# FP4 rounding in 16 GpSimd steps, row selection on ScalarE and VectorE, xqT transposed later, scales read later

**Profile.** The page is one execution under the profiler, slowest core; times in us unless marked ns, Lnnn a source line. Parts: engine busy times, 40 slices in busy tenths (PEclk is TensorE's granted clock), DMA queues, the critical chain, the costliest instruction groups (busy, mean ns, idle before and its releaser), DMA issues.

```text
span 418.2 us, 7544 instructions; the slowest of 8 cores (409.4 to 418.2 us)
## 1 busy us (share of the span) xinstructions
PE 360.2 (86%) x2947; PEld 246.6 (59%) x2947; DVE 250.1 (60%) x388; ACT 226.9 (54%) x537; POOL 241.1 (58%) x185
## 2 busy tenths in 40 slices
PE   0299699979999999979988679978998999998995
PEld 0256566657776555666854456644665676665673
DVE  4336766774546587785555855662758647676333
ACT  1446476843637565766536355733667546656530
POOL 4670166674538746172189998991009991899100
PEclk9999759965859999999999969996999999999998
DMA  8500400000000000000000000000000000000000
GB/s 206 179 0 12 143 1 3 2 1 2 2 2 2 2 2 3 2 2 0 2 0 0 2 0 2 1 2 0 2 0 1 2 2 0 2 2 1 2 2 25
DMA packets 3827, 6.36 MB, mean 15 GB/s; under 512 B 528, under 2 KB 2896, under 8 KB 3536
## 3 DMA queue, kind: packets, MB, share of 16 engines
q1 hardware_dynamic: 3216, 4.67, 3.9%
q10 hardware_dynamic: 576, 1.20, 0.9%
HBM read 5.61 MB, written 0.26 MB: 14 GB/s over the span
## 4 chain that ended last, share of the span: by engine, by line
PE 66%; DVE 13%; ACT 10%; POOL 7%; issue 3%; DMA 1%; DVEq 0%; ACTq 0%
PE pair L1464 51%; PE pair L1830 6%; PE pair L1558 6%; POOL fp_w L695 2%; ACT probs L926 2%; DVE xa L1275 1%; DVE nm L1356 1%; DMA xs<-x 1%; ACT pb L926 1%; POOL fp_y L693 1%; ACT probs L785 1%; ACT probs L777 1%; DVE qsc L1084 1%; POOL st L536 1%; ACT tmp L864 1%
## 5 line engine op out<-in xcount | busy, mean ns | idle before, releaser
L1356 DVE TENSOR_REDUCE nm<-pair 128x1 f32<-128x1024 f32 (+3 forms) x64 | 49.6, 817 | 32.2 <-PE pair L1464 32.1
L695 POOL TENSOR_SCALAR fp_w<-fp_a 128x704 f32<-128x704 f32 (+2 forms) x20 | 42.3, 2116 | 1.8
L785 ACT ACTIVATE probs<-pair,nmx 128x128 f32<-128x128 f32 x128 | 36.4, 375 | 7.0 <-DVE nmx L1178 7.0
L777 ACT ACTIVATE probs<-pair 128x512 f32<-128x512 f32 x32 | 19.2, 600 | 34.5 <-PE pair L1558 34.5
L591 POOL TENSOR_TENSOR probs<-probs,cst 128x512 f32<-128x512 f32 x17 | 21.6, 1270 | 26.3 <-PE pair L1464 15.5
L1171 DVE COPY_PREDICATED pair<-cst,pair 128x512 f32<-128x512 int32 x28 | 19.4, 692 | 25.5 <-PE pair L1464 25.5
L926 ACT ACTIVATE pb<-pair,nm 128x1024 f32<-128x1024 f32 (+3 forms) x32 | 25.1, 793 | 13.2 <-DVE nm L1356 13.2
L1558 PE MATMUL pair<-cst,probs 128*128 128x128 f32 x128 | 28.1, 359 | 4.0 <-ACT probs L777 1.7
L1464 PE MATMUL pair<-kT_hi,qT_hi 64*128 64x512 f32 (+1 forms) x96 | 21.5, 443 | 11.3 <-ACT pb L926 6.8
L926 ACT ACTIVATE probs<-pair,nm 128x1024 f32<-128x1024 f32 (+3 forms) x32 | 25.1, 791 | 11.1 <-DVE nm L1356 11.0
L679 POOL TENSOR_TENSOR fp_a<-fp_a,qsc 128x704 f32<-128x704 f32 (+2 forms) x4 | 5.9, 1485 | 41.3 <-DVE qsc L1084 30.2
(11 more groups left out here) (296 smaller groups left out, 971.9 us busy)
## 6 DMA issues: line engine op xcount, KB each, us to landing
wts<-wtab SPq DMA_DIRECT2D x1, 1216.0 KB, 10.8
hw<-head_w SPq DMA_DIRECT2D x1, 1024.0 KB, 6.6
cst<-ctab ACTq DMA_DIRECT2D x1, 523.0 KB, 11.1
xs<-x SPq DMA_DIRECT2D x1, 512.0 KB, 4.4
wv<-wv_t SPq DMA_DIRECT2D x1, 512.0 KB, 4.3
wo<-wo_t SPq DMA_DIRECT2D x2, 256.0 KB, 5.1
wts<-wtab ACTq DMA_DIRECT2D x1, 384.0 KB, 11.4
row<-rtab ACTq DMA_DIRECT2D x1, 256.0 KB, 11.5
```

The lines of the kernel that those rows point to most:

```text
L695: flink(pool.tensor_scalar((fz0 if n == 3 else fz1)[:, 0:size], fa_, op, None, ALU.is_gt))
L777: act.activation(whole[u % 6].rearrange("p j r -> p (j r)"), bank(6), ACT.Copy).then_inc(win_w.sem, 1)
L785: ins = act.activation(pr[u % 3][:, j, :], S[:, j, P:2 * P], ACT.Exp, bias=nmx[:, u % 4, j:j + 1])
L1356: dve.tensor_reduce(nm1[:, i % 2, h, j:j + 1], scores_of(j, h), X, ALU.max, negate=True).then_inc(s_max, 1)
```

**Starting point.**

| what | value |
|---|---|
| time, median of 3 runs | 432.56 us (429.54 to 433.12) |
| the profiled execution: its own time | 420.12 us |
| its span, slowest core | 418.2 us (all cores 409.4 to 418.2) |
| granted TensorE clock of that core | 0.923 |
| busy PE / DVE / ACT / POOL | 86% / 60% / 54% / 58% |
| chain that ended last | PE 66%, DVE 13%, ACT 10%, POOL 7% |

**Reference program.**

```python
_GRID = [0.0, 0.5, 1.0, 1.5, 2.0, 3.0, 4.0, 6.0]
_MID = [0.25, 0.75, 1.25, 1.75, 2.5, 3.5, 5.0]
def fp4_quant_dequant(x):
    xb = x.reshape(shape[:-1] + (shape[-1] // 16, 16))
    scale = max(max(abs(xb), axis=-1) / 6.0, 1e-12)
    xn = xb / scale
    return (_GRID[searchsorted(_MID, abs(xn))] * sign(xn) * scale).reshape(shape)
def fp4_linear(x, w):
    return einsum('bsk,nk->bsn', fp4_quant_dequant(x), fp4_quant_dequant(w))
h = silu(fp4_linear(x, w_gate)) * fp4_linear(x, w_up)      # 352 wide
g = fp4_linear(h, w_down)
```

**Change tried.** Each comparison of the rounding now carries its multiplication (`is_gt`, then `mult`), which takes the two doublings out: 16 steps a part, not 18; the sum moves to the end. GpSimd waits for the fourth signal of `xn_ready` (the second normalisation of `s0`) before part 0, and does six steps of it, not four, before the last two `rstd_half`. `own_blocks` is gone from GpSimd: ScalarE writes the even blocks times their mask to `tmp`, VectorE adds the odd blocks times theirs in one `scalar_tensor_tensor`, ahead of the first round. The transposes `xqT` move from the end of round 2 to that of round 3. VectorE's scales of parts 2 and 3 move from the end of round 3 into rounds 4 and 5, behind the second row maxima.

```diff
--- before.py
+++ after.py
@@ -117,7 +117,7 @@
 NPAIR = H1 // 2
 PW = 2 * E1
 V_ALL, V_AHEAD = 2 * T, T
-X_AT = {1: ("w0", "w1", "w2"), 2: ("xqT",), 3: ("g0", "u0", "g1", "u1", "g2", "u2", "g3", "u3"),
+X_AT = {1: ("w0", "w1", "w2"), 3: ("xqT", "g0", "u0", "g1", "u1", "g2", "u2", "g3", "u3"),
         7: ("hqT0", "hqT1", "hqT2"), 8: ("down",)}
 X_JOBS = [name for names in X_AT.values() for name in names]
 X_BY_A = [name for name in X_JOBS if name[0] != "u"]
@@ -160,8 +160,8 @@
 T_ORDER = ((0, 1, 2, 4, 3), (1, 2, 0, 4, 3))
 HALF = TQ // 2 * FI
 WN = 2 * 3 * P + FI
-FP4_STEPS = 18
-FP4_BEFORE = 4
+FP4_STEPS = 16
+FP4_BEFORE = 6
 
 
 def program(nc, x, head_w, wv_t, wo_t, wtab, vtab, rtab, ctab, w_gate, w_up, w_down, out):
@@ -189,6 +189,7 @@
         causal_b = sb("causal_b", [P, 2 * P], BF16)
         sel = [cst[:, C_SELA:C_SELA + P], cst[:, C_SELB:C_SELB + P]]
         neg = sb("neg", [P, P])
+        pick = [cst[:, C_PICK + k:C_PICK + k + 1] for k in range(2)]
         mhalf = sb("mhalf", [P, T])
         bqa_s = sb("bqa_s", [P, 1])
         bqs_s = sb("bqs_s", [P, 1])
@@ -425,6 +426,7 @@
         x_full = sem("ffn_filled")
         x_by_a = sem("ffn_drained_by_scalar")
         x_by_v = sem("ffn_drained_by_vector")
+        own_first = sem("own_first")
         xnq_ready = sem("xnq_ready")
         x1q_ready = sem("x1q_ready")
         fp4_abs = sem("fp4_abs_sign")
@@ -646,7 +648,6 @@
                         rstd(b, 2, hst[:, 4, :], hst[:, 3, :])
                 for a in range(2):
                     rstd_half(3 + a, a)
-                pick = [cst[:, C_PICK + k:C_PICK + k + 1] for k in range(2)]
                 fown = [0]
 
                 def flink(ins):
@@ -655,15 +656,8 @@
                     ins.then_inc(f_own, 1)
                     pool.wait_ge(f_own, fown[0])
 
-                def own_blocks(dst, src):
-
-                    flink(pool.tensor_scalar(tmp[:, 0:TQ, :], src[:, 0::2, :], pick[0], None, ALU.mult))
-                    flink(pool.tensor_scalar(tmp[:, TQ:T, :], src[:, 1::2, :], pick[1], None, ALU.mult))
-                    return pool.tensor_tensor(dst, tmp[:, 0:TQ, :], tmp[:, TQ:T, :], ALU.add)
-
-
-                fp4_chain = (5.0, "double", 3.5, "add", 2.5, "add", "double", "sum",
-                             0.75, "step", 1.25, "step", 1.75, "step")
+                fp4_chain = ((5.0, 4.0), (3.5, 2.0), "add", (2.5, 2.0), "add",
+                             (0.75, 1.0), "step", (1.25, 1.0), "step", (1.75, 1.0), "step", "sum")
 
                 def fp4_step(part, n):
 
@@ -683,31 +677,26 @@
                         flink(pool.tensor_scalar(fy_, fa_, 0.25, None, ALU.is_gt))
                     elif n < FP4_STEPS - 1:
                         op = fp4_chain[n - 3]
-                        if op == "double":
-                            flink(pool.tensor_tensor(fz0[:, 0:size], fz0[:, 0:size], fz0[:, 0:size], ALU.add))
-                        elif op == "add":
+                        if op == "add":
                             flink(pool.tensor_tensor(fz0[:, 0:size], fz0[:, 0:size], fz1[:, 0:size], ALU.add))
                         elif op == "sum":
                             flink(pool.tensor_tensor(fy_, fy_, fz0[:, 0:size], ALU.add))
                         elif op == "step":
                             flink(pool.tensor_tensor(fy_, fy_, fz1[:, 0:size], ALU.add))
                         else:
-                            flink(pool.tensor_scalar((fz0 if n == 3 else fz1)[:, 0:size], fa_, op, None, ALU.is_gt))
+                            flink(pool.tensor_scalar((fz0 if n == 3 else fz1)[:, 0:size], fa_, *op, ALU.is_gt, ALU.mult))
                     else:
                         dst = wdq if part == 0 else (
                             xdq if part == 1 else hh[:, (part - 2) * 2:(part - 1) * 2, :]).rearrange("p t n -> p (t n)")
                         pool.tensor_tensor(dst, fy_, fs_, ALU.mult).then_inc(fp4_done, 1)
 
 
+                pool.wait_ge(*xn_ready(b, 4))
                 for n in range(FP4_STEPS):
                     if n == FP4_BEFORE:
                         for a in range(2):
                             rstd_half(5 + a, a)
-                        pool.wait_ge(*xn_ready(b, 6))
-                        own_blocks(xnq, xn).then_inc(xnq_ready, 1)
-                        pool.wait_ge(xnq_ready, 1)
                     fp4_step(0, n)
-                own_blocks(x1q, x1).then_inc(x1q_ready, 1)
                 for part in range(1, 4):
                     for n in range(FP4_STEPS):
                         fp4_step(part, n)
@@ -979,9 +968,15 @@
                         n = min(P, FI - k * P)
                         act.activation(hqT[k][0:n, :], src[0:n, :], ACT.Copy).then_inc(x_by_a, 1)
 
+                def own_even(dst, src, normed):
+                    act.wait_ge(*xn_ready(b, normed))
+                    act.activation(dst, src[:, 0::2, :], ACT.Copy, scale=pick[0]).then_inc(own_first, 1)
+
                 k_hi_part(0, 0)
                 k_hi_part(0, 1)
                 q_hi_part(0)
+                own_even(tmp[:, 0:TQ, :], xn, 6)
+                own_even(tmp[:, TQ:T, :], x1, 6)
                 for i in range(NPAIR + 2):
                     p, r, now, more = i - 1, i - 2, i < NPAIR, i + 1 < NPAIR
                     behind = 0 <= p < NPAIR
@@ -1391,9 +1386,15 @@
                         dve.tensor_tensor(hh[:, t, :], ring_bank("x", name)[:, 0:FI], sg[:, t % 2, :], ALU.mult)\
                            .then_inc(x_by_v, 1)
 
+                def own_both(n, dst, src, even):
+                    dve.wait_ge(own_first, n)
+                    return dve.scalar_tensor_tensor(dst, src[:, 1::2, :], pick[1], even, ALU.mult, ALU.add)
+
                 k_lo_part(0, 0)
                 k_lo_part(0, 1)
                 q_lo_part(0)
+                own_both(1, xnq, xn, tmp[:, 0:TQ, :]).then_inc(xnq_ready, 1)
+                own_both(2, x1q, x1, tmp[:, TQ:T, :]).then_inc(x1q_ready, 1)
                 for i in range(NPAIR + 2):
                     p, r, now, more = i - 1, i - 2, i < NPAIR, i + 1 < NPAIR
                     behind = 0 <= p < NPAIR
@@ -1415,6 +1416,9 @@
                     if now:
                         row_max(i, 1, 0)
                         row_max(i, 1, 1)
+                    if i in (4, 5):
+                        dve.wait_ge(x_by_v, 2 * (i - 3))
+                        fp4_scales(link, i - 2, hh[:, 2 * i - 8:2 * i - 6, :])
                     if behind:
                         pt_part(p, 2)
                         pt_part(p, 0)
@@ -1442,10 +1446,6 @@
                             v_part(m)
                     for name in X_AT.get(i, ()):
                         ffn_part(name)
-                    if i == 3:
-                        for k in range(2):
-                            dve.wait_ge(x_by_v, 2 * (k + 1))
-                            fp4_scales(link, 2 + k, hh[:, 2 * k:2 * k + 2, :])
 
                 dve.wait_ge(x_by_a, len(X_BY_A))
                 dve.wait_ge(out_half, 1)
```

**Predicted.** TensorE was taken to bound layer 1, hardly idling from 321 us on. The terms -4.3 -2 -2 +3.5 +1 -1.5 -1.5 summed to -6.8 us, giving 425.8 us, with a range of 416 to 433 us.

**Outcome.** New time over old: 1.028, so slower.

The changed kernel is slower: 435.81 us median of 4 runs (432.75 to 436.9) beside 431.05 us before (425.63 to 433.12), a ratio of 1.028, 95% interval 1.024 to 1.033. The ratio compares only executions in the chip's faster state, while the median before also holds slower ones, so it is larger than the quotient of the two medians (1.011), and it is the ratio that the traces bear out. The profiled execution took 436.9 us, its slowest core (2) 435.1 us.

What follows compares the result with a forecast made beforehand.

Steps and rivals of the forecast that it cites:

- The wait for xqT: End of round 2: TensorE's 4.3 us wait for the rounded rows goes when the transposes move a round later, -4.3 us.
- the granted clock behind that wait: Behind the xqT wait: clock averages 0.91 for 28 us, 2.5 us lost; if that wait caused it, -2 us.
- The second normalisation freed: GpSimd's new wait ends its stall, for which TensorE stood 3.4 us; six GpSimd steps reach x1's row sums; -2 us.
- The fourth normalisation: Opening layer 1: GpSimd's next comparison now runs beside it and stalls it, +3.5 us of a possible 4.9.
- The new sums: On VectorE, ahead of the first row maxima: the sums taken over from GpSimd cost +1 us.
- The scales of part 1: On VectorE: part 0 ends some 18 us sooner, so these scales may run beside an idle GpSimd, -1.5 us.
- The scales out of round 3: Scales of parts 2 and 3 leave round 3's end, where TensorE is busy only 7.21 of 9 us: -1.5 us.
- The doublings: In GpSimd's rounding: removing two a part is worth little in itself, as rounding costs only where somebody waits for it.
- the stalls: Slower case: fourth normalisation pays 4.9 us, sums and round 5 scales stall, low clock moves; about 435 us, chance 0.13.

**Why the prediction was wrong.**

The main cause of the slowdown is that GpSimd's rounding was put beside VectorE instructions that are held up beside it. The fourth normalisation, which opens layer 1, took 10.71 us in place of 1.11 and TensorE waited 8.0 us for it; with GpSimd made to wait for that normalisation the kernel fell from 1.028 to 1.013 of the time before, and from 254.1 to 247.7 us from a common starting point, the first normalisation of s0, to its end. The second cause is the block scales moved into the middle of rounds 4 and 5: put back, those rounds fell from 23.1 and 26.0 to 18.4 and 21.6 us, and the kernel by 5.7 us from the same starting point. With both undone it took 1.002 (0.998 to 1.006) of the time before, which accounts for all of the loss.

I had forecast 425.8 us, 6.8 less than before; it was 435.81, and by the traces 12.1 us more than before. Two steps failed. The stall of the fourth normalisation was put at 3.5 us; it was 9.6 in place, and 6.4 of them were left at the end. The scales' move was put at -1.5 us and cost 5.7: the term that was farthest off, and in its sign. Step by step:

- **The wait for xqT, forecast at -4.3 us: right.** The wait is gone. Moved alone in the kernel before, the transposes shortened round 2 to 20.0 us, from 26.7 and 27.1 on the two cores that had come to the first round as early, and the way to the end by 4.2 us in the trace; timed, it gave 0.9965 (0.993 to 1.000). I had put another -2 us down to the granted clock behind that wait. The clock of round 2 did rise, from 0.88 to 1.00, but in that kernel round 4 fell to 0.92 and took 1.7 us longer: the low clock moved, and next to nothing of the 2 us was left.
- **The second normalisation freed, forecast at -2 us net of its price: wrong in sign.** It fell from 6.04 to 1.11 us. But GpSimd's six steps then stood beside the four products and sums of `gated_part`, ahead of the row sums of x1; they took 3.24, 4.09, 4.09 and 2.93 us in place of 0.69. I had read the stall as a matter of `tensor_scalar` only. The trace of the kernel before had a sign of more: a `tensor_tensor` of 128x1024, `s<-s,row`, took 2.40 us on the two cores where more of it ran beside a comparison of GpSimd, and 1.87 to 1.95 on the others. The sum over both: the fourth normalisation began 35.6 us behind the first on every core, against 34.6 before (31.9 on the two cores that kept a granted clock of 1.00 where it was 0.66 for ten us on the others), so +1.0 to +3.7. The Trainium skill states the wider rule, in GPSIMD Engine Reference, Specifications: the SBUF interfaces are shared, with contention for VectorE instructions in a 2-port mode or with two SBUF inputs. The trace agrees, with 0.69 against 4.09 us for a product with two SBUF inputs.
- **The fourth normalisation, forecast at +3.5 of at most 4.9 us: the right mechanism and the wrong size, +9.6.** I took the cap from the one stalled normalisation in sight. That one waited out two whole GpSimd steps, of 2.10 and 3.16 us; this one began with GpSimd's comparison and waited out three, 3.99 + 2.54 + 3.99 us. A stall is not a surcharge on an instruction; it is as long as what GpSimd runs, and four small tiles paid it three times. With it taken away round 0 came 8.5 us sooner on five cores, and the end 6.4.
- **The new sums, forecast at +1 us: too small.** Beside an idle GpSimd they took 0.75 us each. Beside its steps they took 2.74 and 4.20 us on the slowest core, 0.75 and 3.06 on five others, by where in GpSimd's sequence they fell; that is most of the 4 us by which three cores were longer than the other five. With both causes undone and this stall taken away too, round 0 began at 45.1 us and not at 48.1, but the end came only 0.3 to 0.4 us sooner, as the stall came back in the scales of part 1.
- **The scales of part 1, forecast at -1.5 us as GpSimd would be done with the weights 18 us sooner: in part luck.** In the changed kernel their two constant steps fell from 1.8 + 2.2 to 0.2 + 0.2 us. But GpSimd was done only 10 us sooner (68.4 us behind the first normalisation against 78.9), and the steps found it idle because they themselves came 13 us or more later, behind the late round 0. With both causes undone they still ran into it, 0.2 + 2.2 us on five cores and 1.5 to 1.9 + 0.2 on three.
- **The scales out of round 3, forecast at -1.5 us: wrong in sign, and the second cause.** I saw TensorE idle for 1.8 of 9 us at the end of round 3 and took what left that place for a gain. I didn't price where it went: behind the second row maxima, ahead of copies that TensorE's products wait for. With the scales at the end of round 3 TensorE was busy for 16.61 of 18.40 us in round 4 and for all 21.60 in round 5; with them in the middle of these rounds it stood for 2.9 and 2.7 us. The net cost was 5.7 us.
- **The doublings, worth little: right, for a better reason than I had.** A comparison with its multiplication took 3.99 us on 128x1120 where one alone took 3.04. The 16 steps alone brought the kernel to 1.001 (0.994 to 1.008) of its time.

The prediction named a slower case, the stalls, with 435 us, at a chance of 0.13. The direction and one mechanism came true; that the number fits is luck. It was 2.4 us above 432.56 us, the time of the kernel before as then measured, a ratio of 1.006 and not 1.028; it had the fourth normalisation at 4.9 us and not 9.6, and in round 5 a stall of the scales, not their place. The queue behind the last power was in GpSimd's timeline of the kernel before: the next steps of the weights took 3.05, 2.56 and 3.04 us. Three of them, and not the one stall seen, would have given over 8 us.

What used up the gains of the freed normalisation and of xqT in the kernel with both causes undone is the start. Its rounds 0 to 3 are 5.2 us shorter than before, and it comes to round 0 5.2 us late: 1.0 by the later fourth normalisation, 3.0 by the sums' stall, and about 1.2 between the two that no run separates (the two sums themselves, 0.75 us each, are in it). Open are the 4.2 us that the later xqT saves in one trace against the 1.5 us timed, and what the row selection gone from GpSimd is worth by itself; no run tried it alone.

**What to carry to other kernels.**

Before GpSimd is given elementwise work that starts earlier, list every VectorE instruction beside it that reads and writes SBUF only, above all the small ones on the path (reductions and reciprocals kept their time here): each can wait out a whole GpSimd instruction, so the price is up to one step of GpSimd for each, not a percentage. Removing a wait of GpSimd can be the slowdown, as a wait may be all that kept a short chain on VectorE free; a wait for the end of that chain took the stall away here, at no cost that could be measured; shorter GpSimd pieces might too, which no run tried. A wait can also only move the collision: ask what GpSimd will meet later. Work that is moved off a busy spot must be priced where it lands, by who waits there.

**What the runs showed of the hardware.**

- VectorE instructions with only SBUF operands (`tensor_scalar`, `tensor_tensor`, `scalar_tensor_tensor`) ended 0.03 to 0.6 us behind the GpSimd instruction beside them, a `tensor_tensor` on 128x1024 0.8 to 1.1 us behind: 0.69 us became 4.09, 0.18 became 3.65, 0.75 became 4.20.
- It is not so each time. In round 5 of the changed kernel a scale step took 0.35 us, where 0.18 is its least, and ended 1.8 us ahead of the 2.56 us comparison on 128x704 beside it; no run shows why.
- The stall goes both ways: GpSimd's comparison without a multiplication took 3.05 us with no product of VectorE beside it and 3.90 us beside one, the one with it 3.99 and up to 4.31.
- Reductions (0.68 us out of SBUF) and reciprocals (0.35 us) of VectorE kept their time beside a busy GpSimd, and so did what reads PSUM.
- On GpSimd a second operation in a comparison cost about 30%: 3.04 to 3.99 us on 128x1120, 1.49 to 1.92 on 128x512, 1.97 to 2.57 on 128x704.
